# Second layer's chunked scan written out step by step, with decay sums taken once and the state folded to 48 rows

**Profiler page.** One profiled execution on the slowest core, in us unless ns is written; L12 is line 12 of the kernel. 1 busy time (PEld: TensorE's weight loads), 2 busy tenths in 40 slices (PEclk: granted clock), 3 DMA queues, 4 the chain that ended last, 5 costly groups with the idle time before them and its releaser, 6 DMA issues. The chain is left out here.

```text
span 4677.2 us, 53936 instructions
## 1 busy us (share of the span) xinstructions
PE 3797.6 (81%) x18180; PEld 2252.0 (48%) x18180; DVE 3277.4 (70%) x3830; ACT 1843.2 (39%) x2788; POOL 2053.3 (44%) x1233
## 2 busy tenths in 40 slices
PE   4677867787678767878689999999689868988968
PEld 3333433333333333345467777777445445555522
DVE  6899879987999699947633333333539967777765
ACT  4544454446444644412222222222356612222235
POOL 4299819982899279914500000000546633333300
PEclk9899979998899889988789999999899978888889
DMA  4176726672667056748776666666551222222121
GB/s 151 44 221 220 203 68 223 214 200 91 201 222 210 17 174 222 219 167 287 269 260 230 240 235 232 237 244 221 196 194 71 80 77 65 64 64 62 61 78 61
DMA packets 318303, 770.79 MB, mean 165 GB/s; under 512 B 39394, under 2 KB 168982, under 8 KB 314454
## 3 DMA queue, kind: packets, MB, share of 16 engines
q1 hardware_dynamic: 297094, 688.85, 45.5%
q0 software_dynamic: 16128, 66.07, 4.0%
q10 hardware_dynamic: 4944, 14.22, 0.8%
HBM read 615.45 MB, written 153.58 MB: 164 GB/s over the span
## 5 line engine op out<-in xcount | busy, mean ns | idle before, releaser
L825 POOL TENSOR_TENSOR c_cb<-c_h,c_cb 128x768 f32<-128x768 f32 x576 | 1027.9, 1811 | 32.3 <-DVE c_h L798 25.9
L719 PE MATMUL c_py<-c_cb,ss2d_ident 128*128 128x512 f32 (+1 forms) x2304 | 875.1, 514 | 4.5 <-POOL c_cb L825 4.1
L719 PEld LDWEIGHTS c_py<-c_cb,ss2d_ident 128*128 128x128 f32 x2304 | 424.6, 199 | 392.4 <-issue 336.3
L1673 POOL DMA_INDIRECT g_ye<-yd,l_yat x72 | 77.9, 1082 | 993.0 <-DVE g_eps L1588 972.8
L798 DVE TENSOR_TENSOR_SCAN c_h<-c_a,c_carry,c_pb 128x768 f32<-128x768 f32 x288 | 509.9, 1798 | 0.0
L1387 PE MATMUL m_ph<-m_xt,m_wt 128*128 128x256 f16 x4212 | 482.5, 274 | 4.1 <-DMA m_wt<-wsp 3.6
L740 ACT ACTIVATE c_a<-ss2d_dt,ss2d_aneg 128x768 f32<-128x768 f32 x432 | 402.5, 933 | 192.8 <-DVE c_h L798 170.3
L705 PE MATMUL c_pb<-ss2d_bc,ss2d_sel 96*64 96x512 bf16 (+3 forms) x1152 | 235.3, 356 | 288.9 <-DVE c_h L798 240.4
L1401 PE MATMUL m_py<-m_wt,m_hh 128*128 128x384 f16 x1872 | 462.7, 326 | 0.0
L1435 ACT ACTIVATE m_act_out<-m_ph,m_b 128x256 f32<-128x256 f32 x468 | 196.0, 470 | 656.9 <-PE m_ph L1387 656.9
L1387 PEld LDWEIGHTS m_ph<-m_xt,m_wt 128*128 128x128 f16 x4212 | 409.9, 98 | 57.3 <-issue 3.9
(11 more groups left out here) (321 smaller groups left out, 7143.0 us busy)
## 6 DMA issues: line engine op xcount, KB each, us to landing
m_wt<-wsp SPq DMA_DIRECT2D x78, 2304.0 KB, 8.5
c_cb<-cd SPq DMA_DIRECT2D x384, 384.0 KB, 4.1
c_cb<-cd SPq DMA_DIRECT2D x384, 192.0 KB, 3.8
c_bb<-cd SPq DMA_DIRECT2D x96, 384.0 KB, 5.1
xs<-a_zero SPq DMA_DIRECT2D x75, 384.0 KB, 4.5
c_bb<-cd SPq DMA_DIRECT2D x96, 192.0 KB, 4.4
o_wc<-in_wm POOLq DMA_DIRECT2D x24, 768.0 KB, 10.0
wsp<-o_ws POOLq DMA_DIRECT2D x24, 768.0 KB, 7.5
```

What stands on the lines that cost most here:

```text
L719: ins = nc.tensor.matmul(py[:, top:end], ident[:, :], cb[m % CBUFS][:, top:end], start=False, stop=n == NS - 1)
L825: nc.gpsimd.tensor_tensor(cb[m % CBUFS][:, :], h[m % HBUFS][:, :], cb[m % CBUFS][:, :], ALU.mult).then_inc(weighed, 1)
```

**Timings so far.**

- measured time: 4668.57 us
- profiled execution, own time: 4678.97 us
- its span: 4677.2 us
- first operation of the scan stage: 3753.12 us
- last VectorE operation of the stage starts: 4479.78 us
- one step of the scan, from the starts of `bn_aggr`: (4459.0 - 3793.4) / 35: 19.0 us

**Reference program.**

```python
def ssd_minimal_discrete(X, A, Bm, Cm, block_len):
    ...
    A_cumsum = jnp.cumsum(A, axis=-1)
    L = jnp.exp(segsum(A))
    Y_diag = jnp.einsum('bclhn,bcshn,bhcls,bcshp->bclhp', Cm, Bm, L, X)
    decay_states = jnp.exp(A_cumsum[:, :, :, -1:] - A_cumsum)
    states = jnp.einsum('bclhn,bhcl,bclhp->bchpn', Bm, decay_states, X)
    ...                                     # states carried from chunk to chunk
    state_decay_out = jnp.exp(A_cumsum)
    Y_off = jnp.einsum('bclhn,bchpn,bhcl->bclhp', Cm, states, state_decay_out)
    return (Y_diag + Y_off).reshape(b, seqlen, h, p), final_state
...
y, _ = ssd_minimal_discrete(x_inner * dt[..., None], A[None, None, :] * dt, B_state, C_state, CHUNK)
y = y + x_inner * D_param[None, None, :, None]
mu = jnp.mean(y, axis=-1, keepdims=True)
var = jnp.mean((y - mu) ** 2, axis=-1, keepdims=True)
y = (y - mu) * jax.lax.rsqrt(var + 1e-05) * gamma + beta
y = y * jax.nn.silu(z)
y = y @ W_out                               # added to x by the caller
```

**Change tried.** The loops of all engines are written out as straight code for steps -2 to 36, and the waits take constants. The step's cumulative sums, formerly three small matmuls, a ScalarE copy and an exponential in each step, are made once for all steps (`sums`, `decay_sums`), and GpSimd reads `da` directly without the small copy `dab`. C times B stays in spare columns of `px`, and VectorE reads it there. The state of an image lies as 48 rows of 384 columns (heads 0 to 5 in rows 0 to 15, 6 to 11 in rows 32 to 47, against zero-padded B and C) where it was 16 rows of 768. The exponential of the decay is taken in place in PSUM, and `m` reads it from there; `r` has one buffer instead of two. The gate is three VectorE operations instead of four. SyncE loads x, C, z and the residual in separate steps, each after the wait that frees its own buffer, and the first loads are split over several semaphores.

```diff
-            def load(q, b):
-                sp.wait_ge(x_turned, free(q * 2 + b))
-                sp.wait_ge(yoff, q * 2 + b + CREDIT - 1)
-                sp.dma_start(xc[b]...); sp.dma_start(bt[b]...); sp.dma_start(ctr[b]...)
-            def load_tok(q, b):
-                sp.wait_ge(added, free(q * 2 + b))
...
-            with sp.Fori(1, NQ) as q:
-                for b in range(IMAGES):
-                    load(q, b)
-                    load_tok(q, b)
-                    sp.dma_start(og[b, q - 1], xo[b][:, :]).then_inc(xo_out[b], 16)
+            for t in range(-2, TURNS):
+                if 0 <= t + 1 and t + 3 < TURNS:
+                    sp.wait_ge(yoff, t + 2)
+                    load_c(t + 3)
+                if 0 <= t and t + 2 < TURNS:
+                    sp.wait_ge(gated, t + 1)
+                    load_sz(t + 2)
+                if t + 4 < TURNS:
+                    sp.wait_ge(x_turned, t + 3)
+                    load_x(t + 4)
+                if 0 <= t:
+                    sp.wait_ge(added, t + 1)
+                    store(t)
+                    if t + 2 < TURNS:
+                        load_xin(t + 2)
...
         @block.tensor
-                nc.tensor.matmul(psm[:, CUM:SUF], upto[:, :], a, start=True, stop=True)
-                nc.tensor.matmul(psm[:, SUF:TOT], beyond[:, :], a, start=True, stop=True)
-                nc.tensor.matmul(psm[:, TOT:SMALL], ones[:, :], a, start=True, stop=True).then_inc(sums_ready, 1)
+            def sums():
+                pe.wait_ge(prepared, 2)
+                for j, tri in enumerate((upto, beyond, ones)):
+                    ins = nc.tensor.matmul(pd[:, j, 0:NT * HEADS], tri[:, :], da[:, :, HEADS:], start=True, stop=True)
+                ins.then_inc(summed, 1)
...
+            for t in range(-2, TURNS):
+                if 0 <= t + 1 < TURNS:
+                    from_state(t + 1)
+                    within(t + 1)
+                    to_state(t + 1)
+                if t + 2 < TURNS:
+                    front(t + 2)
...
+                if t >= 0:
+                    turn_y(t)
+                if t + 2 < TURNS:
+                    decay(t + 2)
+                if t >= 0:
+                    product(t)
...
         @block.scalar
-                nc.scalar.activation(ex[:, :, :].rearrange("p (j h) l -> p j (h l)", j=3), pd[:, :, :], ACT.Exp).then_inc(ex_ready, 1)
+                nc.scalar.activation(pd[:, :, :], pd[:, :, :], ACT.Exp).then_inc(ex_ready, 1)
...
         @block.gpsimd
+            def spread(t):
+                if t >= 1:
+                    pool.wait_ge(d_ready, t)
...
+                nc.gpsimd.tensor_tensor(r[:, :, :],
+                                        da[:, tile_of(t), HEADS:].rearrange("p (h a) -> p h a", a=1).to_broadcast([P, HEADS, P]),
...
+            spread(0)
+            for t in range(TURNS):
+                skip(t)
+                decayed_x(t)
+                if t + 1 < TURNS:
+                    spread(t + 1)
...
         @block.vector
-                nc.vector.tensor_tensor(m[:, :, :], ex[:, :, :],
+                nc.vector.tensor_tensor(m[:, :, :].rearrange("p (j h) l -> p j h l", j=3), pd[:, :, :].rearrange("p j (h l) -> p j h l", l=P),
...
-                gate_chain(nc.vector.tensor_scalar(y[b][:, :], y[b][:, :], mv[b][:, 0:1], rstd[b][:, :], ALU.subtract, ALU.mult))
-                gate_chain(nc.vector.tensor_tensor(y[b][:, :], y[b][:, :], gamma[:, :], ALU.mult))
-                gate_chain(nc.vector.tensor_tensor(y[b][:, :], y[b][:, :], beta[:, :], ALU.add))
+                nc.vector.scalar_tensor_tensor(out=y[b][:, :], in0=y[b][:, :], scalar=mv[b][:, 0:1], in1=gamma[:, :],
+                                               op0=ALU.subtract, op1=ALU.mult).then_inc(centred, 1)
...
+                nc.vector.scalar_tensor_tensor(out=y[b][:, :], in0=y[b][:, :], scalar=rstd[b][:, :], in1=beta[:, :],
+                                               op0=ALU.mult, op1=ALU.add).then_inc(scaled, 1)
...
+            for t in range(-2, TURNS):
+                if t >= 1:
+                    add(t - 1)
+                if t >= 0:
+                    gate(t)
+                if 0 <= t + 1 < TURNS:
+                    outputs(t + 1)
+                if t + 2 < TURNS:
+                    weights(t + 2)
```

More of the change, by code:

```diff
@@ L1902 @@
 HH = HEADS // 2
-B_AT, CUM, SUF, TOT, SMALL = P, P + NS, P + NS + HEADS, P + NS + 2 * HEADS, P + NS + 3 * HEADS
+TURNS = NQ * IMAGES
+LOW = 2 * NS
+ROWS2 = LOW + NS
 def mamba_scan(nc, c, w, x, sz, dt_raw, xbc, out):
@@ L1935, in mamba_scan @@
[L1935 to L1943, removed]
@@ L1944, in mamba_scan @@
-        block = s.block()
[L1946 to L1951, removed]
+        px, ps, pd, py = (s.ps("px", [P, 2, BANK]), s.ps("ps", [P, BANK]), s.ps("pd", [P, 3, BANK]), s.ps("py", [P, 2, BANK]))
+        xc_in, ct_in, sz_in, xin_in, xo_out = ([s.sem(f"{x}{b}") for b in range(IMAGES)]
+                                               for x in ("xc_in", "ct_in", "sz_in", "xin_in", "xo_out"))
@@ new lines, in mamba_scan @@
+        (raw_in, tri_in, row_in, wo_in, set_up, one_set, a_exp, e_ready, one_ready, ln_ready, steps0, prepared, summed, es_ready, x_turned,
+         x_copied, xdt_ready, gm_ready, m_ready, d_ready, ex_ready, r_ready, xd_ready, xde_ready, ydiag, yoff, ds_ready, weighed, decayed, updated,
+         combined, skipped, moments, var_ready, root_steps, rstd_ready, centred, scaled, gated, yt_ready, yt_copied, out_ready,
+         added) = (s.sem(x) for x in (
+             "raw_in tri_in row_in wo_in set_up one_set a_exp e_ready one_ready ln_ready steps0 prepared summed es_ready x_turned "
+             "x_copied xdt_ready gm_ready m_ready d_ready ex_ready r_ready xd_ready xde_ready ydiag yoff ds_ready weighed decayed updated "
+             "combined skipped moments var_ready root_steps rstd_ready centred scaled gated yt_ready yt_copied out_ready "
+             "added").split())
@@ L1953, in banks, with tile_of, heads, by_head @@
+        block = s.block()
+        SET_UP = 2 + 4 * IMAGES
+        def tile_of(t):
+            return t % IMAGES * NQ + t // IMAGES
+        def heads(t, rows=P, n=HEADS):
+            return t.rearrange("p (h a) -> p h a", a=1).to_broadcast([rows, n, HP])
+        def by_head(t, n=HEADS):
+            return t[:, :].rearrange("p (h c) -> p h c", h=n)
         def banks(t):
@@ new lines, in load_xin, with store @@
+            def load_xin(t):
+                q, b = divmod(t, IMAGES)
+                sp.dma_start(xin[b][:, :], xg[b, q]).then_inc(xin_in[b], 16)
+            def store(t):
+                q, b = divmod(t, IMAGES)
+                sp.dma_start(og[b, q], xo[b][:, :]).then_inc(xo_out[b], 16)
+            for tile, src in ((raw[:, :, :], dt_raw), (dtb[:, :], w["dt1_b"]), (alog[:, :], w["a1_log"])):
+                sp.dma_start(tile, src).then_inc(raw_in, 16)
+            for tile, src in ((ident[:, :], c["ident"]), (upto[:, :], c["upto"]), (beyond[:, :], c["beyond"])):
+                sp.dma_start(tile, src).then_inc(tri_in, 16)
@@ new lines, in _ @@
+            load_x(0)
+            sp.wait_ge(set_up, SET_UP)
+            load_c(0)
+            load_x(1)
+            load_c(1)
+            for tile, src in ((d1[:, :], w["d1"]), (gamma[:, :], w["gamma"]), (beta[:, :], w["beta"])):
+                sp.dma_start(tile, src).then_inc(row_in, 16)
+            for b in range(IMAGES):
+                load_sz(b)
+            sp.dma_start(wo[:, :, :], w["w_out1"]).then_inc(wo_in, 16)
+            for b in range(IMAGES):
+                load_xin(b)
@@ L2019, in decay, with front @@
[L2019 to L2022, removed]
+            pe.wait_ge(tri_in, 48)
+            pe.wait_ge(set_up, SET_UP)
+            def front(t):
+                q, b = divmod(t, IMAGES)
+                pe.wait_ge(xc_in[b], q * 32 + 32)
+                pe.wait_ge(ct_in[b], q * 32 + 32)
+                if t >= 1:
+                    pe.wait_ge(weighed, t)
+                for j in range(SLOTS):
+                    nc.tensor.transpose(px[:, j // DC, (j % DC) * P:(j % DC + 1) * P], xc[b][:, j, :], ident[:, :])
+                nc.tensor.transpose(px[:, 0, D:D + NS], bt[b][:, :], ident[0:NS, 0:NS])
+                nc.tensor.matmul(px[:, 1, D:BANK], bt[b][:, :], ca[b][0:NS, :], start=True, stop=True).then_inc(x_turned, 1)
@@ new lines, in sums, with decay @@
+            def sums():
[3 more added lines that the diff above has]
+                ins.then_inc(summed, 1)
+            def decay(t):
+                pe.wait_ge(r_ready, t + 1)
+                if t == 0:
+                    pe.wait_ge(es_ready, 3)
+                else:
+                    pe.wait_ge(m_ready, t)
@@ L2023, in decay, with from_state @@
                 for j in range(3):
-                    ins = nc.tensor.matmul(pd[:, j, :], beyond[:, :], r[b][:, 4 * j:4 * j + 4, :], start=True, stop=True)
```

(214 more changed lines are left out.)

162 lines of the change are left out of this document (43 added, 119 removed).

**Estimate beforehand.** With the load ring gone, TensorE was to bound the step: 15.5 us plus 0.7 for hand-over, 16.2 us. 36 times 2.8 us saved is 101 us, plus about 4 for split first loads: 4564 us, range 4520 to 4610.

**Effect.** The edit saved 3.5% of the run time.

The changed kernel takes 4510.3 us (median of four runs, 4508.78 to 4512.45) against 4673.64 us of the kernel before beside it: a ratio of 0.9652, 95% interval 0.9634 to 0.9671, or 163 us less. The prediction had 4564 us, in a range of 4520 to 4610. The direction was right, and the gain was half as large again as the 105 us forecast.

A forecast was written before the change was run, and what follows sets the result against it.

The forecast's parts named there:

- Late loads: Scan step: a ring from residual add through SyncE's store and loads to turns of x sets the 19.0 us step.
- The 7.5 us from add to turns: Scan step: time from residual add to TensorE's turns of x, claimed to go when x is issued two steps ahead.
- The mask: VectorE's mask in each scan step: still meets GpSimd's spread and keeps its mean of 2.5 us.
- TensorE's floor: TensorE in each scan step: 17.1 us busy at clock 0.87, less 1.6 us, leaves 15.5 us as the next bound.
- hand-overs to VectorE and back: TensorE, once a scan step: waiting on VectorE adds 0.7 us, making 16.2 us a step.
- The small sums: TensorE in each scan step: three small sums leave, taking off 1.6 us a step.
- Start and end: First loads of the scan: splitting them gives perhaps 4 us.
- The risk named: TensorE granted half its clock in written-out code: 27 us a step, about 4950 us; chance of slower 0.03.

**Why the forecast had the direction right and the gain too small.**

The main cause of the gain of 163 us: a step of the scan went from 19.02 to 14.26 us because TensorE, which waited in nearly every step for late loads and in some for VectorE's mask and the add behind it, and ran a quarter of the time at half clock (a mean granted clock of 0.87), now shows no gap and runs at its full clock (1.00). Where the 4.76 us came from, by runs that each put one part into the kernel before or took it out of the changed one:

- **Late loads.** The forecast said that a ring from the residual add through SyncE's store and loads to the turns of x set the step, and that taking the loads out would free it. That held. With x, B and C issued ahead of the store and nothing else changed, a step fell from 19.02 to 17.20 us and the time by 1.17% (0.9883, 0.9856 to 0.9909). With the old order put back into the changed kernel, a step rose from 14.26 to 16.81, 82.6 us in all, and TensorE again waited for the load. The 7.5 us from add to turns that were to leave the ring were for the most part time in which TensorE had other work; what it waited in the kernel before, from 3800 to 4250 us, is in the waits view (us in total, times, longest):

```profile
PE s_px L2007 <- DMA s_ct<-xbc: 41.4, 23, 2.6
```

  That is 1.8 us in each of 23 steps.
- **The mask.** The forecast let VectorE's mask keep its mean of 2.5 us, since it would still meet GpSimd's spread. That was wrong, though it entered no term of the sum: it overlooked that one input moves to PSUM. Before, the mask had two inputs in SBUF; in nine of the 36 steps it took 3.66 us or more and in the others 1.76 to 2.01, and where it ran into the spread the timeline of the kernel before shows why:

```profile
4101.21 2.75 POOL L2156 TENSOR_TENSOR s_r<-s_dab,s_upto 128x1536 f32<-128x1536 f32 x1
...
4101.91 3.66 DVE L2211 TENSOR_TENSOR s_m<-s_ex,s_gm 128x1536 f32<-128x1536 f32 x1 [2.33 <-ACT s_ex L2117]
```

  It ended 1.61 us after the spread's end, about its length alone, so the two ran one after the other. Read from PSUM it takes 1.76 us in all 36 steps beside the same 2.75 us spread. This is what the Trainium skill says in "GPSIMD Engine Reference", section "8. Key points": GpSimd shares its SBUF interfaces with VectorE and contends with VectorE instructions that have two SBUF inputs; these traces agree. The mask from PSUM alone gave 0.59 us a step, and on top of the early loads 1.09. Both together brought the step to 16.11 us, 2.91 of the 4.76, more than the 1.82 and 0.59 that they gave alone add up to.
- **TensorE's floor.** The step that failed most: the forecast divided TensorE's busy time by steps, 17.1 us at a granted clock of 0.87, took off the three small matmuls of the cumulative sums, and used the 15.5 us left as the floor, plus 0.7 for hand-overs to VectorE and back. That took the clock of the kernel before for a given. In the changed kernel it is 1.00, there is no hand-over to pay, and the step is 14.26 us. The 1.94 us between 16.2 and 14.26, 35 times, are 68 us. An estimate from the kernel before alone comes close: 17.1 us at 0.87 are about 14.9 us at 1.00, if a matmul takes longer as the clock falls (decay: 2.74 us at 1.00, 4.96 at 0.50), and without the small sums about 14. In the kernel before the lost clock went with the waits for loads: of its 23 waits from 3800 to 4250 us, 18 have a fall to half clock right behind them, as here behind the wait that ends at 4057.05 (windows view; the clock is the third number from the end):

```profile
4050.00:4055.00 5.00, 5.00 (x32) 3.38 (x30) 4.90 (x7) 0.00 (x0) 0.00 (x0) 1.00 0.57 181
4055.00:4060.00 5.00, 3.23 (x19) 2.71 (x19) 4.77 (x9) 1.10 (x2) 1.16 (x1) 0.84 0.20 58
4060.00:4065.00 5.00, 5.00 (x10) 2.51 (x9) 1.67 (x2) 1.43 (x5) 4.03 (x4) 0.50 0.00 0
```

  With the old order of loads put back into the changed kernel the clock fell from 1.00 to 0.94. But waits are not the whole of it: with the early loads and the mask from PSUM in the kernel before, TensorE shows no gap, and the clock was still 0.91.
- **The small sums.** Put at 1.6 us a step, from busy times that were in part at half clock and overlap one another; back in the changed kernel they cost 0.97 in the mean (14.26 to 15.23) and 0.87 at the full clock. That the step grew by what TensorE had more to do shows that TensorE sets it. This error worked against the first: with 0.97 in place of 1.6 the forecast would have had a step of about 16.8 us and been further off.
- **Start and end.** Put at 4 us for the split first loads; the part of the stage ahead of its first norm lost 7.2 us and the part behind the last 5.0. No run divides these by cause.
- **The written-out code.** Not a term of the sum, rightly: writing out the loops of the kernel before took 0.45 us off a step and 0.2% off the time (0.998, 0.9969 to 0.9991), and beside early loads and the mask from PSUM it did nothing (16.10 against 16.11 us).
- **The risk named**, half clock throughout, didn't come: the clock went the other way.

What is left of the 4.76 us, 1.85, is not divided by an experiment of its own. In the kernel before with early loads and the mask from PSUM, steps at the full clock took 14.86 us, 0.60 above the changed kernel's, which the small sums can account for; the other 1.25 us are stretches at half clock, most of about 7 us and 48 us apart, though TensorE's records show no gap ahead of them. Neither written-out loops nor a wider matmul to the state ended them, and the changed kernel with the small sums back doesn't have them, so the sums alone aren't their cause. Which part of the change ends them is open. At the full clock the shorter gate, the folded state and the rest of the rewriting show no gain of their own: with the small sums in it, the changed kernel's step of 15.13 us is not below those 14.86.

**What to carry to other kernels.**

When a busy time is to become the floor of a step, read the granted clock of the stretch with it, and give the floor at that clock and at the full one: waits that leave can take a part of the clock's loss with them (0.87 to 0.91 with the late loads and the mask's hold gone; the whole change brought 1.00). Before a VectorE operation is costed beside GpSimd, count its SBUF inputs: here those with two that met a GpSimd operation ran before or after it, and the mask with one input from PSUM ran beside it. A store that waits for a result should not stand ahead of a load that doesn't need that result in the same queue's order.

**What the runs showed of the hardware.**

- VectorE and GpSimd did not share time when both had two SBUF inputs to read: whichever came second ended about its own length after the first, 1.61 and 1.62 us (mask, 1.76 alone), 2.62 (spread, 2.75 alone), 0.81 (a gate operation, 1.01 alone). The changed kernel still pays for it in one place: VectorE's product of x and dt (`s_xdt`) takes 2.12 us where it is 0.96 alone, and ends 0.81 us after GpSimd's product of x and D (`s_xd`; 4107.51 after 4106.70). The recorded starts do not always tell which comes second. In the kernel before with early loads and the mask from PSUM, GpSimd's `s_xd`, recorded 0.24 us ahead of a VectorE addition, took 2.86 us for 1.81 and ended 1.68 us after it, while the addition kept its 0.94.
- A busy share of 100% on TensorE says little about the step. From 3800 to 4250 us the changed kernel and the kernel before with early loads and the mask from PSUM both show 450.00 us busy, with steps of 14.26 and 16.11 us; most of the difference lies in the granted clock, 1.00 and 0.91:

```profile
3800.00:4250.00 450.00, 450.00 (x2044) 276.06 (x2044) 391.17 (x508) 110.72 (x192) 187.56 (x94) 1.00 0.28 86
```

```profile
3800.00:4250.00 450.00, 450.00 (x1976) 280.86 (x1976) 358.34 (x474) 113.15 (x196) 191.76 (x112) 0.91 0.24 72
```

  The first row is the changed kernel, the second the other. The Trainium skill says in "Trainium Kernel Development and Optimization", section "Performance Expectations", that matmul busy time is a bad metric for how close a kernel is to roofline (the most that the chip could do), because matmuls are pipelined. These rows agree that it does not tell the two kernels apart, though what differs here is the clock.
